# A Mamba block with a routed FFN on one core: prologue, epilogue and final pass cut into groups and tiles, and the scans' last columns kept by transfers

## What was changed

- The state ring `h` goes from 8 slots to 12, the ring `c_bc` from 4 to 2.
- The last columns of four scans (`carry`) are copied by a transfer of the sync engine and no longer by ScalarE.
- For sections 1 to 7 the dt row is written to HBM and read back on all partitions, no longer spread by a matmul into a shared bank; ScalarE makes the second softplus input (`soft_input`), VectorE's `keep_relu` is gone, and `make_delta` takes the maximum itself.
- Matmuls of 512 columns in `PLAN` are cut into two of 256, each with its own place; `PLAN` is new.
- The prologue: small inputs have semaphores of their own, `in_sb` is issued by ScalarE, the clearing of `slot_rows` moves to step 20 of section 0, section 1's input norm comes before section 0's conv on VectorE, two channel groups are convolved by VectorE and two by TensorE, `dx` transposes go straight to `y_ps`, 40 idle transposes run first.
- The epilogue goes tile by tile; VectorE makes its `x1`; the last section's `uT` is all ScalarE's; 130 idle transposes follow the last count.
- The last expert isn't scatter-added: all rows without it are normalised and stored first; its own rows are gathered, completed, normalised and written over the stored ones.

```diff
...
-RH = 8
+RH = 12
 RC = 4
-RB = 4
+RK = 4
+RB = 2
 LAG = 6
+HALF_SEC = SEC // 2
 LAST = NSEC - 1
...
+def pool_makes(n):
+    return n % 2 == 1 and n // NST != LAST
...
+            def spread_dt(f):
+                sp.dma_start(dt_rows[f:f + 1, :], bt[0:1, :]).then_inc(dt_stored, 16)
+                store_c(f)
+                sp.wait_ge(dt_stored, 16 * f)
+                sp.dma_start(soft[:, DG - 1, 0:SEC], dt_rows[f, :].partition_broadcast(P)).then_inc(dt_in, 16)
+            def save_carry(n):
+                if is_saved(n):
+                    sp.wait_ge(scans, DG * (n + 1))
+                    first = DG * n % RH
+                    with nc.allow_non_contiguous_dma(reason="one number per scan"):
+                        sp.dma_start(carry[:, n % NST, :], h[:, first:first + DG, SEC - 1]).then_inc(carry_done[n % RK], 16)
...
+                for j in range(STEPS // 8):
+                    if c < LAST and 8 * j <= PLAN["take_xp"][0] < 8 * (j + 1):
+                        wait_emptied(sp, "xp", f)
+                        spread_dt(f)
+                    save_carry(NST * c + 2 * j)
+                    save_carry(NST * c + 2 * j + 1)
+                    if 8 * c + RB + j < ALL // 8:
+                        load_c(8 * c + RB + j)
...
-            sp.wait_ge(added, 16 * ST * EXPERTS + 16)
+            sp.wait_ge(added, 16 * ST * LATE + 16)
...
+            def clear_slots():
+                pool.wait_ge(empty_made, 2)
+                pool.dma_start(slot_rows.rearrange("(t p) c -> p t c", p=P),
+                               empty_row.rearrange("p (a c) -> p a c", a=1).to_broadcast([P, SLOTS // P, ROW]))\
+                    .then_inc(scattered, 16)
...
+            first_rstd(1)
+            front_shift(1)
             for g in range(DG):
                 make_dx(0, g)
-            front_shift(1)
...
+                    if c == 0 and k == 20:
+                        clear_slots()
...
+            pool.memset(yg[:, :, :], 0.0).then_inc(yg_zeroed, 1)
             for e in range(EXPERTS):
...
+                if e == LATE:
+                    continue
...
+            def late_rstd(t):
+                pool.wait_ge(lmv_done, t + 1)
+                pool.tensor_scalar(lveps[:, t:t + 1], lmv[:, t, 1:2], EPS, None, ALU.add).then_inc(lveps_done, 1)
+                pool.wait_ge(lveps_done, t + 1)
+                pool.tensor_tensor(lrstd[:, t:t + 1], lveps[:, t:t + 1], mhalf[:, 0:1], ALU.pow)\
+                    .then_inc(lrstd_done, 1)
+            def late_rows(t):
+                pool.wait_ge(lo_done, t + 1)
+                pool.indirect_dma_start(
+                    out[:, :], bass.IndirectOffsetOnAxis(ap=gidx[:, LATE % 2, t:t + 1], axis=0),
+                    lo[:, t, :], None, bounds_check=TOK - 1, oob_is_err=False).then_inc(late_out, 16)
...
+            for t in range(ST):
+                pool.indirect_dma_start(
+                    yg[:, t, :], None, y_rows[:, :],
+                    bass.IndirectOffsetOnAxis(ap=gidx[:, LATE % 2, t:t + 1], axis=0),
+                    bounds_check=TOK - 1, oob_is_err=False).then_inc(yg_in, 16)
...
+            late_rstd(2)
+            late_rstd(3)
+            pool.wait_ge(out_stored, 16 * (NT // FT))
+            late_rows(0)
+            late_rows(1)
+            late_rstd(4)
+            for t in range(2, ST):
+                late_rows(t)
...
-            def save_carry(n):
-                if (n // NST) % PERB != PERB - 1:
-                    act.wait_ge(scans, DG * (n + 1))
-                    first = DG * n % RH
-                    act.activation(carry[:, n % NST, :], h[:, first:first + DG, SEC - 1], ACT.Copy)\
-                        .then_inc(carry_done, 1)
...
+            def soft_input(f, g):
+                act.activation(delta[:, f % 2, g, :], dt_row(f), ACT.Identity, bias=dtb_sb[:, g:g + 1],
+                               scale=dtw_sb[:, g:g + 1]).then_inc(input_done, 1)
...
+            act.dma_start(in_sb[:, :, :], in_w.rearrange("(k p) n -> p k n", p=P)).then_inc(in_proj_in, 16)
...
+            def keep_warm(bank, times):
+                for _ in range(times):
+                    pe.transpose(bank[:, 0:P], ident[:, :], ident[:, :])
...
+            def project_xi(f, g, piece):
+                bank, h, k = bank_of("xi", f, g), piece // KD, piece % KD
+                if piece == 0:
                     open_bank("xi", f, g)
                     for kd in range(KD):
                         wait_emptied(pe, "xnT", f, kd)
-                mm = pe.matmul(bank, in_sb[:, k, g * P:(g + 1) * P], xnT[:, k, :], start=(k == 0), stop=(k == KD - 1))
-                if k == KD - 1:
+                mm = pe.matmul(bank[:, half_of(h)], in_sb[:, k, g * P:(g + 1) * P], xnT[:, k, half_of(h)],
+                               start=(piece == 0), stop=(k == KD - 1), skip_group_check=True)
+                if piece == 2 * KD - 1:
                     mm.then_inc(filled, 1)
...
+            def last_channels(i):
+                pe.wait_ge(gated, QT * LAST + i + 1)
+                for g in range(DG):
+                    mm = pe.transpose(banks[:, 4 + i, g * P:(g + 1) * P], z[LAST % 2][:, i, g * P:(g + 1) * P],
+                                      ident[:, :])
+                mm.then_inc(last_ygT, 1)
+            def last_project(i):
+                pe.wait_ge(last_ygT_taken, i + 1)
+                for g in range(DG):
+                    mm = pe.matmul(y_ps[i][:, 0:DIM], ygT[:, i, g * P:(g + 1) * P], out_sb[:, g, :],
+                                   start=(g == 0), stop=(g == DG - 1))
+                mm.then_inc(last_out, 1)
...
+            keep_warm(y_ps[QT - 1], 130)
...
-                if g == 0 and n >= 2:
-                    least(dve, carry_done, SAVED[n - 2])
...
-            def keep_relu(f, g):
-                dve.wait_ge(abs_done, DG * (f + 1))
-                mm = dve.tensor_scalar(delta[:, f % 2, g, :], bank_of("dt", f), dtw_sb[:, g:g + 1],
-                                       minus_dtb[:, g:g + 1], ALU.mult, ALU.max)
-                if g == DG - 1:
-                    mm.then_inc(emptied_by("dt", f), 1)
             def make_delta(f, g):
-                wait_emptied(dve, "dt", f)
+                dve.wait_ge(input_done, DG * f + g + 1)
                 dve.wait_ge(soft_ln, DG * f + g + 1)
-                dve.scalar_tensor_tensor(out=delta[:, f % 2, g, :], in0=delta[:, f % 2, g, :],
-                                         scalar=dtb_sb[:, g:g + 1], in1=soft[:, g, 0:SEC],
-                                         op0=ALU.add, op1=ALU.add).then_inc(delta_done, 1)
+                if f == 0:
+                    dve.scalar_tensor_tensor(out=delta[:, 0, g, :], in0=y_ps[g], scalar=dtb_sb[:, g:g + 1],
+                                             in1=soft[:, g, 0:SEC], op0=ALU.add, op1=ALU.add)\
+                        .then_inc(delta_done, 1)
+                    return
+                dve.scalar_tensor_tensor(out=delta[:, f % 2, g, :], in0=delta[:, f % 2, g, :], scalar=0.0,
...
+            def first_conv(n, g):
+                if n == 0:
+                    wait_emptied(dve, "xi", 0, g)
+                    dve.tensor_scalar(xc[:, g, :], xi[:, g, HALO:], cw_sb[:, g, HALO:TAPS], None, ALU.mult)\
+                        .then_inc(first_tap, 1)
+                    return
+                dve.wait_ge(halo_done, 1)
+                dve.wait_ge(first_tap, 2 * (n - 1) + g - 1)
+                dve.scalar_tensor_tensor(out=xc[:, g, :], in0=xi[:, g, n - 1:n - 1 + SEC], scalar=cw_sb[:, g, n - 1:n],
+                                         in1=xc[:, g, :], op0=ALU.mult, op1=ALU.add).then_inc(first_tap, 1)
...
+            for n in range(TAPS):
+                for g in FIRST_GROUPS[:2]:
+                    first_conv(n, g)
...
+            def last_x1(i):
+                dve.wait_ge(last_rstd, i + 1)
+                if i == 0:
+                    dve.wait_ge(scattered, scattered_through(LAST - 1))
+                    dve.wait_ge(y_stored, 16 * LAST)
+                dve.tensor_scalar(rows[:, i, :, 0:DIM], xb[:, i:i + 1, :].to_broadcast([P, 2, DIM]), mv2[:, i, 0:1],
+                                  rstd2[:, i:i + 1], ALU.subtract, ALU.mult).then_inc(x1_done, 1)
...
+            def late_stats(t):
+                add_bias(LATE, t)
+                dve.wait_ge(yg_in, 16 * ST)
+                dve.scalar_tensor_tensor(out=yl[:, t, :], in0=eo[:, t, :], scalar=xg[:, LATE % 2, t, DIM:DIM + 1],
+                                         in1=yg[:, t, :], op0=ALU.mult, op1=ALU.add).then_inc(yl_done, 1)
+                dve.wait_ge(yl_done, t + 1)
+                dve.bn_stats(lstat[:, t, :], yl[:, t, :]).then_inc(lst_done, 1)
+                dve.wait_ge(lst_done, t + 1)
+                dve.bn_aggr(lmv[:, t, :], lstat[:, t, :]).then_inc(lmv_done, 1)
+            def late_normalise(t):
+                dve.wait_ge(lrstd_done, t + 1)
```

(139 more changed lines are left out.)

479 lines of the change are left out of this document (298 added, 181 removed).

## The program it belongs to

```python
# x: (2, 2048, 256).  Mamba: DI=512, state 16, conv taps 4.  FFN: 8 experts, hidden 1024, top 2, capacity 640
xn = layernorm(x) * norm_w + norm_b
xi, z = split(xn @ in_proj_w.T)
xc = silu(causal_depthwise_conv(xi, conv_w) + conv_b)
xp = xc @ x_proj_w.T                       # 33 wide: dt, B (16), C (16)
delta = softplus(xp[..., :1] * dt_w[:, 0] + dt_b)
h[t] = exp(delta[t] * -exp(A_log)) * h[t-1] + delta[t] * B[t] * xc[t]   # (512, 16), per batch row
y = sum_n(h * C) + xc * D_skip
x1 = layernorm(x + x + (y * silu(z)) @ out_proj_w.T)
gates = softmax(x1 @ router_w + router_b);  each expert takes its first 640 of the tokens that chose it
out = layernorm(x1 + sum_e gate_e * (gelu(x1 @ w1[e] + b1[e]) @ w2[e] + b2[e]))
```

## Where the time went without the edit

| what | before |
|---|---|
| time, median of 3 | 1380.57 us (1378.71 to 1382.34) |
| profiled execution: time, span | 1385.24 us, 1383.4 us |
| busy over the span: PE, ACT, DVE, POOL | 1188.9, 915.8, 873.3, 869.3 us |
| 0 to 60 us: PE busy | 27.19 us |
| 650 to 800 us: PE, ACT, DVE, POOL busy | 138.25, 133.13, 127.42, 127.97 us |
| 1010 to 1055 us: PE busy, granted clock | 18.44 us, 0.61 |
| 1055 to 1352 us: PE busy, granted clock | 290.42 us, 0.98 |
| 1352 to 1383 us: PE, DVE, ACT busy | 0.00, 13.78, 15.82 us |

### Its profile

The page is one execution under the profiler, slowest core; times in us unless marked ns, Lnnn a source line. Parts: engine busy times, 40 slices in busy tenths (PEclk is TensorE's granted clock), DMA queues, the critical chain, the costliest instruction groups (busy, mean ns, idle before and its releaser), DMA issues. The chain is left out here.

```text
span 1383.4 us, 19205 instructions
## 1 busy us (share of the span) xinstructions
PE 1188.9 (86%) x6960; PEld 915.5 (66%) x6960; DVE 873.3 (63%) x1221; ACT 915.8 (66%) x1567; POOL 869.3 (63%) x554
## 2 busy tenths in 40 slices
PE   1778899989989988998998899788764999999990
PEld 0356677757757866775776687587652777777770
DVE  1358788788988889888788888998820111111114
ACT  1579889889979988898898898888621111111114
POOL 1148597677798889779878978989932222212123
PEclk9999899999999999999999999999976999999995
DMA  8100021002113110311301211132102322333318
GB/s 233 62 31 33 31 77 47 32 31 78 46 55 85 47 51 36 92 38 44 92 31 46 72 39 41 44 140 93 39 23 75 71 80 61 83 95 91 92 18 253
DMA packets 61278, 94.30 MB, mean 68 GB/s; under 512 B 9376, under 2 KB 48053, under 8 KB 61056
## 3 DMA queue, kind: packets, MB, share of 16 engines
q1 hardware_dynamic: 50912, 78.60, 17.4%
q0 software_dynamic: 10272, 14.47, 5.1%
HBM read 70.98 MB, written 27.63 MB: 71 GB/s over the span
## 5 line engine op out<-in xcount | busy, mean ns | idle before, releaser
L568 POOL TENSOR_TENSOR ch<-h,c_bc 128x1024 f32<-128x1024 f32 x256 | 606.7, 2382 | 121.8 <-DVE h L1214 115.5
L1214 DVE TENSOR_TENSOR_SCAN h<-decay,carry,banks 128x512 f32<-128x512 f32 x384 | 479.5, 1269 | 75.2 <-PE banks L942 58.3
L674 ACT ACTIVATE decay<-delta,nega 128x512 f32<-128x512 f32 x512 | 360.6, 714 | 65.4 <-DVE h L1214 62.2
L942 PEld LDWEIGHTS banks<-ident,uT 128*128 128x128 f32 x2048 | 245.3, 144 | 206.1 <-issue 121.3
L942 PE MATMUL banks<-ident,uT 128*128 128x128 f32 x2048 | 323.9, 283 | 50.4 <-DVE h L1214 24.1
L951 PE MATMUL banks<-ident,ch 128*128 128x128 f32 x2048 | 309.8, 277 | 5.2 <-POOL ch L568 5.1
L951 PEld LDWEIGHTS banks<-ident,ch 128*128 128x128 f32 x2048 | 245.4, 144 | 6.1 <-POOL ch L568 6.1
L655 POOL DMA_INDIRECT y_rows<-eo_w,gidx x40 | 61.8, 1544 | 240.8 <-DVE eo_w L1446 235.5
L919 ACT ACTIVATE hid<-banks,b_sb 128x640 f32<-128x640 f32 x64 | 50.8, 794 | 245.1 <-PE banks L1188 245.1
L1214 DVE TENSOR_TENSOR_SCAN h<-decay,banks 128x512 f32<-128x512 f32 x128 | 152.5, 1210 | 44.2 <-PE banks L942 37.8
L684 ACT ACTIVATE uT<-dxT_odd,bcT 128x512 f32<-128x512 f32 x224 | 152.9, 710 | 0.0
(11 more groups left out here) (140 smaller groups left out, 1343.1 us busy)
## 6 DMA issues: line engine op xcount, KB each, us to landing
c_bc<-c_rows SPq DMA_DIRECT2D x64, 512.0 KB, 3.7
w_even<-in_w_dram SPq DMA_DIRECT2D x8, 1024.0 KB, 9.1
w_odd<-in_w_dram SPq DMA_DIRECT2D x8, 1024.0 KB, 7.9
slot_rows<-rows POOLq DMA_DIRECT2D x1, 5160.0 KB, 25.9
xg<-slot_rows SPq DMA_DIRECT2D x8, 645.0 KB, 4.5
x_in<-in_x_dram SPq DMA_DIRECT2D x8, 512.0 KB, 6.5
xb<-in_x_dram SPq DMA_DIRECT2D x8, 512.0 KB, 7.9
y_rows<-rows SPq DMA_DIRECT2D x8, 512.0 KB, 6.5
```

Source lines behind the costliest of these rows:

```text
L568: pool.tensor_tensor(ch[:, j % RC, :, :], h[:, k % RH:k % RH + 2, :], c_bc[:, q % RB, n % 2:n % 2 + 1, :].to_broadcast([P, 2, SEC]), ALU.m ...
L674: act.activation(decay[:, k % RD, :], delta[:, c % 2, g, :], ACT.Exp, scale=nega[:, n % NST, g:g + 1]).then_inc(decay_done, 1)
L942: mm = pe.transpose(u_ps[k % 2][:, tcol(i)], uT[:, n % 2, i, g * P:(g + 1) * P], ident[:, :])
L1214: dve.tensor_tensor_scan(h[:, k % RH, :], decay[:, k % RD, :], u_ps[k % 2], start, ALU.mult, ALU.add).then_inc(scans, 1)
```

## On the chip

The kernel now needs 5.5% less time.

The changed kernel takes 1303.83 us (median of 4, 1302.73 to 1307.88) against 1380.66 us of the kernel before: ratio 0.9449, 95% interval 0.9424 to 0.9474, so 76.8 us less. The profiled execution of the changed kernel took 1307.88 us, its span is 1306.2 us; that of before took 1385.24 us, its span is 1383.4 us. Both profiled executions lie 4 to 5 us above their medians, and their difference is that of the medians.

What follows compares the result with a forecast made beforehand. The prediction took four stages in a row, with TensorE the fullest engine in the steps. Gains of 32 + 4 + 10 + 20 = 66 us gave 1315 us, range 1290 to 1340.

Steps and rivals of the forecast that it cites:

- Prologue: Before the first scan: inputs some 14 us sooner, transposes not holding first u 5 us, cutting by group 13 us; together 32 us.
- Steps: The scan sections: TensorE is the fullest engine, so the gain is small, net 4 us.
- The first term: In the steps: TensorE's 17.1 us wait for the relu holding the shared bank disappears; half counted, 8 us gained.
- The second term: In section 0: the moved clearing meets the c_bc loads and the carries' small transfers; 4 us taken off.
- The carries: In the steps: ScalarE loses the carry copies but gains four inputs a section; no separate size given.
- The price that was feared on the other side: In the steps: 96 carries each delayed 1 us would eat 96 us, giving 1411 us; chance of slower 0.03.
- Epilogue with the last section and the start of the experts: After the scans: output projections by tile overlap gating and norm, GpSimd freed of last section's uT, experts started warm; 10 us.
- warm start: At the start of the experts: a warm start, counted within the epilogue's 10 us without its own size.
- End: After the last matmul: the normalising pass moves under the last expert, about 11 us replace 31; gain 20 us.

Runs made afterwards that it cites:

- relu on VectorE: The changed kernel with the second softplus input of the next section made by VectorE again, at steps 44 and 45, not by ScalarE: 1330.01 us, ratio 0.9627.

## Looking back

### Why the prediction was right, and where its steps were off

It said 1315 us (1290 to 1340), faster by 66 us; it is 1303.83 us, faster by 76.8 us. The main cause, as forecast, is work outside the scans: 34.4 us less before the first scan (85.5 to 51.1 us), 18.0 us less after the last matmul (31.9 to 13.9 us) and 13.3 us less between the last scan and the experts, together 65.7 us of 77.2 us of span.

- **Prologue, forecast 32 us, measured 34.4 us.** Right in size. The prediction gave 14 us of it to the clearing of slot_rows, a store of 5.16 MB that occupied the transfer engines while the small inputs were loaded. That held: with it put back at the start of the changed kernel a bias row of 2 KB landed after 20.3 us instead of 2.3 us, the first scan moved from 51.1 to 61.4 us and the kernel took 1316.15 us; with it alone moved in the kernel before, the first scan moved from 85.5 to 67.9 us and the kernel took 1362.84 us against 1377.67 us. So it is worth 10.3 to 17.6 us by the first scan, by what stands beside it, and 12.3 to 14.8 us by the kernel's time. All other changes of the prologue together (order and semaphores of the inputs, section 1's norm ahead of section 0's conv, the conv split between two engines, softplus by group, idle transposes) are worth 16.8 to 24.1 us, against 18 us forecast; which of them gives what wasn't run. The Trainium skill, "DMA: Bandwidth & Descriptors", section "Issuing engines are not separate DMA queues", says that transfers started by different engines run on the same 16 DMA engines and interleave. The trace agrees: with the clearing put back the bias row, issued by the sync engine at 7.6 us, released VectorE only at 27.9 us while GpSimd's clearing ran.
- **Steps, forecast 4 us, measured 4.6 us in sections 0 to 6.** The sum is near by luck, for both of its terms failed, and the errors cancel: 8 us of gain were forecast and 5.0 us measured, 4 us of loss were forecast and 0.4 us measured. The first term was half of TensorE's wait for the relu that holds a shared bank (17.1 us in six sections). That wait is gone, but a longer one took its place: TensorE waits for uT five times, 29.9 us in all, while ScalarE works through the softplus of the next section, now sixteen operations instead of twelve, and after one such wait the granted clock was 0.50. In section 3 steps 40 to 47 fell from 18.9 to 12.7 us and steps 48 to 55 rose from 15.3 to 21.3 us; sections 1 to 6 together gained 5.0 us of 708. With the sixteen operations spread over steps 46 to 51 the stretch took 21.6 us, and the kernel 1322.65 us. The second term took off 4 us for the clearing in section 0. It is as long as before (25.9 us from issue to landing, 24.4 us now), but section 0 took 110.5 us before and 110.9 us after, and 110.4 us with the clearing put back at the start: nothing is lost there that shows.
- **The carries.** That ScalarE loses the copies was counted as nothing. With them put back on ScalarE and the ring left at twelve slots the kernel took 1311.19 us, 7.4 us more, an amount whose interval just touches that of the changed kernel. The Trainium skill, "ScalarE: Activation LUTs", section "What ACT_TABLE_LOAD costs", gives 186 ns plus 0.833 ns an element for an activation without pointer operands. By this an estimate for these four elements is 189 ns, nearly all of it fixed; the trace agrees, with 193 ns. The price that was feared on the other side, late transfers of one number per element, didn't come: the median landing is 2.0 us, and no scan waited for one. What the ring of twelve slots is worth by itself wasn't run.
- **Epilogue with the last section and the start of the experts, forecast 10 us, measured 20.2 us.** This is the term that was mis-sized. The stretch from the last scan to the experts got 13.3 us shorter (55.0 to 41.7 us). The last section's scans took 4.7 us less, which the term was to hold by freeing GpSimd of uT there (its busy time in that section fell from 93.13 to 84.70 us). The experts took 2.2 us less, 1.8 us of them in the first matmuls of expert 0 (8.85 us instead of 10.66 us), the "warm start". The granted clock in the epilogue is 0.92 instead of 0.63, TensorE having been kept busy with idle transposes. How much each part gives (work by tile, x1 on VectorE, clock, uT) wasn't separated, so the cause of the 20.2 us is argued, not shown.
- **End, forecast 20 us, measured 18.0 us.** Right: with the last expert treated as the others, the stretch after the last matmul was 32.0 us again and the kernel took 1321.93 us, 18.1 us more.

### What to carry to other kernels

Look first at the stretches in which the main loop doesn't run: here a wait of 22 us for a small input at the start (12.3 to 14.8 us of time) and a pass at the end that can hide under matmuls (18.1 us) were each worth more than the whole new plan of 512 steps (about 9 us). In the loop ask, piece by piece, which engine is busy for the whole stretch; relieving a wait in one piece can move the same work into the next if another engine is full there. And a plan by step numbers for in-order engines has two edges: an operation too late starves its reader, one too early stops its own engine, and here either plan cost more (19 and 26 us) than all that the new plan had won in the loop.

### What the runs showed of the hardware

- Transfers of one 4-byte number per packet were cheap here. With 96 carries of 512 numbers each (49152 numbers) the packets under 512 bytes went from 9376 to 60279, the median landing was 2.0 us, and what the scans waited for was TensorE, ScalarE's decay and issue, never a transfer. From 84 to 120 us, around the clearing, five of them landed after 1.9 to 16.0 us (median 8.5 us), and still no scan waited.

```profile
DMA packets 112770, 97.10 MB, mean 74 GB/s; under 512 B 60279, under 2 KB 98316, under 8 KB 112542
```

```profile
L481 SPq DMA_DIRECT2D carry<-h x96: 593/594/689, 57.5 to 864.8; - x96
...
DMA to landing us min/median/max: 1.9/2.0/16.0
```

- Matmuls of 512 columns cut into two of 256 cost TensorE no busy time that shows: in sections 1 to 6 the four groups that were cut (xi, z, conv and xp) were busy for 199.3 us with 512 columns and 199.7 us with 256, while all weight loads rose from 500.2 to 572.5 us. A few records may be missing from either trace.
- A warm clock at the start of the experts hung on little. After the same 130 idle transposes TensorE idled 0.97 to 1.70 us until the first rows landed in four profiles (the changed kernel, the last expert like the others, the softplus spread, the carries back), and expert 0's first 32 matmuls took 8.85 us. In two others it idled 1.76 us (clearing put back) and 2.42 us (relu on VectorE); the granted clock at their start was 0.60 and 0.65, and they took 10.54 and 10.27 us, near the 10.66 us of the kernel before.
